# First routed layer of a graph and expert network: rank products between quarters of the shared expert's up products, down products behind the last rank

## What was changed

The up steps are cut into quarters of three matmuls. Steps 0 and 1 stay as they are; then come the transposes of the routing rows, and the up steps 2 to 5 follow with one rank product behind each quarter. The down products stand behind the last of them, and their additions on VectorE behind the computation of the places.

```diff
-            def shared_up(j):
+            def shared_up(j, between=lambda q: None):
                 m, hf = j // 2, j % 2
                 if j >= 2:
                     pe.wait_ge(s_sact, j - 1)
-                for n in range(2):
-                    for k in range(KD):
+                for q in range(4):
+                    for p_ in range(3 * q, 3 * q + 3):
+                        n, k = p_ // KD, p_ % KD
                         mm = pe.matmul(bank(4 + 2 * (j % 2) + n), SW[n][:, k, m * P:(m + 1) * P], LT[:, k, hf * NH:(hf + 1) * NH], start=(k == 0), stop=(k == KD - 1))
-                mm.then_inc(s_sg_mm, 1)
+                    if q == 3:
+                        mm.then_inc(s_sg_mm, 1)
+                    between(q)
+
+            def ranks(n):
+
+                t, k = n // 2, n % 2
+                if n >= 2:
+                    pe.wait_ge(s_rank, n - 1)
+                for hf in range(2):
+                    mm = pe.matmul(bank(2 * (n % 2) + hf), rowsT[0:NX, 1 + k, t * P:(t + 1) * P], rowsT[0:NX, 0, hf * 512:(hf + 1) * 512], start=True, stop=True)
+                mm.then_inc(s_rr_mm, 1)
             logits(0, LT, LG, lambda: shared_up(0))
-            for j in range(1, 6):
-                shared_up(j)
+            shared_up(1)
             pe.wait_ge(s_rt_in, 1)
...
             mm.then_inc(s_rt_mm, 1)
-            pe.wait_ge(s_rt_ev, 3)
+            for j in range(2, 6):
+                def between(q):
+                    n = (j - 2) * 4 + q
+                    if n == 0:
+                        pe.wait_ge(s_rt_ev, 3)
+                    ranks(n)
+                shared_up(j, between)
             pe.wait_ge(s_sact, 6)
             for n in range(2 * NT):
-
-                t, k = n // 2, n % 2
-                if n >= 2:
-                    pe.wait_ge(s_rank, n - 1)
-                for hf in range(2):
-                    mm = pe.matmul(bank(2 * (n % 2) + hf), rowsT[0:NX, 1 + k, t * P:(t + 1) * P], rowsT[0:NX, 0, hf * 512:(hf + 1) * 512], start=True, stop=True)
-                mm.then_inc(s_rr_mm, 1)
-
                 t, hf = n // 2, n % 2
                 if n >= 4:
                     pe.wait_ge(s_so_ev, n - 3)
```

On ScalarE the Silu of steps 2 to 5 moves behind the three copies of the routing rows. On VectorE:

```diff
+            shared_act(0)
+            shared_act(1)
             dve.wait_ge(s_tri, 1)
             for n in range(2 * NT):
...
                 dve.wait_ge(s_rr_mm, n + 1)
                 r_ = psum[:, 2 * (n % 2):2 * (n % 2) + 2, :].rearrange("p a b -> p (a b)")
                 sync()
-                step(dve.tensor_scalar(rjunk, r_, rk[:, 1, k, t:t + 1], 0.0, ALU.is_gt, ADD, accum_out=rk[:, 4, k, t:t + 1]))
-                sync()
                 if n:
                     dve.wait_ge(s_rank, n)
+                step(dve.tensor_scalar(rjunk, r_, rk[:, 1, k, t:t + 1], 0.0, ALU.is_gt, ADD, accum_out=rk[:, 4, k, t:t + 1]))
+                sync()
                 dve.scalar_tensor_tensor(rjunk, r_, rk[:, 1, k, t:t + 1], earlier[:, N - P - t * P:2 * N - P - t * P], ALU.is_equal, MULT,
                                          accum_out=rk[:, 9, k, t:t + 1]).then_inc(s_rank, 1)
-                dve.wait_ge(s_rank, n + 1)
+                if n % 4 == 3:
+                    shared_act(2 + n // 4)
+            dve.wait_ge(s_rank, 2 * NT)
+            for k in range(2):
+                step(dve.tensor_tensor(rk[:, 10, k], rk[:, 4, k], rk[:, 9, k], ADD))
...
+            dve.tensor_copy(rk[:, 11, 1], rk[:, 10, 0]).then_inc(s_idx, 1)
+            for n in range(2 * NT):
                 t, hf = n // 2, n % 2
                 x_ = XN[:, t, hf * HD:(hf + 1) * HD]
                 dve.wait_ge(s_so_mm, n + 1)
                 dve.tensor_tensor(x_, bank(4 + n % 4, HD), x_, ADD).then_inc(s_so_ev, 1)
```

More of the change, by code:

```diff
@@ L1409, in _, with shared_silu @@
             router_exp(0)
-            for j in range(6):
+            def shared_silu(j):
                 act.wait_ge(s_sg_mm, j + 1)
@@ L1414, in _ @@
                 act.activation(SG[:, j % 2, :], bank(4 + 2 * (j % 2)), ACT.Silu).then_inc(s_ssilu, 1)
+            shared_silu(0)
+            shared_silu(1)
             for j in range(3):
@@ L1418, in _ @@
                 act.activation(rowsT[0:NX, j, :], psum[0:NX, b0:b0 + 2, :].rearrange("p a b -> p (a b)"), ACT.Copy).then_inc(s_rt_ev, 1)
+            for j in range(2, 6):
+                shared_silu(j)
             def expert(e, reuse):
@@ L2009, in _, with shared_act @@
             dve.tensor_tensor(rt[:, 4], rt[:, 8], rt[:, 9], ADD).then_inc(s_rt_in, 1)
-            for j in range(6):
+            def shared_act(j):
                 m, hf = j // 2, j % 2
@@ L2020, in _ @@
                 sync()
+                if n:
+                    dve.wait_ge(s_rank, n)
                 step(dve.tensor_scalar(rjunk, r_, rk[:, 1, k, t:t + 1], 0.0, ALU.is_gt, ADD, accum_out=rk[:, 4, k, t:t + 1]))
                 sync()
-                if n:
-                    dve.wait_ge(s_rank, n)
                 dve.scalar_tensor_tensor(rjunk, r_, rk[:, 1, k, t:t + 1], earlier[:, N - P - t * P:2 * N - P - t * P], ALU.is_equal, MULT,
                                          accum_out=rk[:, 9, k, t:t + 1]).then_inc(s_rank, 1)
-                dve.wait_ge(s_rank, n + 1)
[L2028 to L2031, removed]
+                if n % 4 == 3:
+                    shared_act(2 + n // 4)
+            dve.wait_ge(s_rank, 2 * NT)
             for k in range(2):
@@ L2044, in _ @@
             dve.tensor_copy(rk[:, 11, 1], rk[:, 10, 0]).then_inc(s_idx, 1)
+            for n in range(2 * NT):
+                t, hf = n // 2, n % 2
+                x_ = XN[:, t, hf * HD:(hf + 1) * HD]
+                dve.wait_ge(s_so_mm, n + 1)
+                dve.tensor_tensor(x_, bank(4 + n % 4, HD), x_, ADD).then_inc(s_so_ev, 1)
             def expert(e):
```

## The computation

```python
def _L0_ffn_ref(x, Wr, w1, w3, w2, s1, s3, s2):      # 8 experts, top 2, capacity 320
    logits = flat @ Wr
    probs = jax.nn.softmax(logits, axis=-1)
    topk_p, topk_i = jax.lax.top_k(probs, TOP_K)
    topk_p = topk_p / jnp.clip(topk_p.sum(-1, keepdims=True), 1e-09)
    ...
    score = jnp.where(assigned, w_tok, -jnp.inf)
    order = jnp.argsort(-score, axis=1)[:, :capacity]
    ...
    dispatch = flat[order]
    gate = jax.nn.silu(jnp.einsum('ech,ehi->eci', dispatch, w1))
    up = jnp.einsum('ech,ehi->eci', dispatch, w3)
    expert_out = jnp.einsum('eci,eih->ech', gate * up, w2)
    expert_out = expert_out * weight_sel[..., None]
    routed = routed.at[order.reshape(-1)].add(expert_out.reshape(-1, h))
    shared = jax.nn.silu(flat @ s1) * (flat @ s3) @ s2
    return (routed + shared).reshape(b, s, h)
```

## Where the time went without the edit

| | |
|---|---|
| time, median of 3 runs | 3608.96 us (3606.57 to 3610.87) |
| the profiled execution: time, span | 3607.89 us, 3606.2 us |
| TensorE matmul busy | 3274.7 us, 91% |
| VectorE busy | 1631.7 us, 45% |
| ScalarE busy | 1128.6 us, 31% |
| GpSimd busy | 1031.8 us, 29% |
| chain that ended last, by engine | PE 74%, DVE 15%, ACT 5% |
| up products of this layer (L1050) | 1755.8 to 1818.6 us |
| first rank product, first matmul of the experts | 1823.56 us, 1923.15 us |

### Its profile

How to read it: one execution, slowest core, us unless ns; L and a number is a source line. 1 busy time by engine, 2 the same in 40 slices (tenths; PEclk the granted TensorE clock), 3 DMA queues, 4 the chain that set the end, 5 groups by cost and what they waited for, 6 DMA issues and landing times.

```text
span 3606.2 us, 38307 instructions
## 1 busy us (share of the span) xinstructions
PE 3274.7 (91%) x15329; PEld 2698.0 (75%) x15329; DVE 1631.7 (45%) x2486; ACT 1128.6 (31%) x1588; POOL 1031.8 (29%) x551
## 2 busy tenths in 40 slices
PE   3999992999999999998996998699999999999967
PEld 3998882777778888874443555588889999999955
DVE  8448888888976766636150000422122111211131
ACT  1224443555556565632101112311112211221112
POOL 5750002567676767720001000201101111111100
PEclk9999996999999999999997999799999999999978
DMA  3433225233333444320206332421111111111056
GB/s 100 126 117 110 71 62 188 89 98 108 102 104 111 143 144 138 98 97 0 79 0 216 123 127 79 140 75 36 35 41 55 56 46 41 50 45 44 14 199 245
DMA packets 203292, 338.36 MB, mean 94 GB/s; under 512 B 20971, under 2 KB 149159, under 8 KB 202226
## 3 DMA queue, kind: packets, MB, share of 16 engines
q1 hardware_dynamic: 140658, 282.51, 23.3%
q10 hardware_dynamic: 54272, 36.18, 3.2%
q0 software_dynamic: 8192, 17.32, 1.5%
HBM read 266.03 MB, written 71.57 MB: 94 GB/s over the span
## 4 chain that ended last, share of the span: by engine, by line
PE 74%; DVE 15%; ACT 5%; issue 3%; DMA 2%; POOL 1%; SPq 0%; ACTq 0%; DVEq 0%; POOLq 0%
PE psum L874 17%; PE psum L849 8%; PE psum L1142 6%; PE psum L1143 6%; PE psum L1144 6%; PE psum L1163 6%; PE psum L1162 6%; PE psum L1099 5%; DVE junk L1744 3%; PE psum L953 2%; PE psum L955 2%; PE psum L954 2%; PE psum L1050 2%; DVE PMf L1771 2%; PE psum L894 1%
## 5 line engine op out<-in xcount | busy, mean ns | idle before, releaser
L828 POOL TENSOR_TENSOR RWl<-RWr,RWh 128x1152 fp32r<-128x1152 f32 (+2 forms) x48 | 140.9, 2959 | 1258.1 <-ACT RWh L1446 1258.1
L1142 PE MATMUL psum<-RWh,HTh 128*128 128x384 f32 (+1 forms) x1216 | 428.7, 353 | 0.0
L1143 PE MATMUL psum<-RWl,HTh 128*128 128x384 f32 (+1 forms) x1216 | 421.2, 346 | 0.0
L1144 PE MATMUL psum<-RWh,HTl 128*128 128x384 f32 (+1 forms) x1216 | 420.6, 346 | 0.0
L1162 PE MATMUL psum<-Yh,AF 128*128 128x384 f32 (+2 forms) x1152 | 400.4, 348 | 0.0
L1163 PE MATMUL psum<-Yl,AF 128*128 128x384 f32 (+1 forms) x1152 | 400.1, 347 | 0.0
L754 POOL TENSOR_TENSOR HBl<-HBr,HBh 128x1024 fp32r<-128x1024 f32 x96 | 242.7, 2529 | 275.0 <-ACT HBh L1308 275.0
L874 PE MATMUL psum<-PMh,HBh 128*128 128x512 f32 x768 | 306.0, 398 | 0.3 <-DVE PMl L1783 0.3
L874 PE MATMUL psum<-PMl,HBh 128*128 128x512 f32 x768 | 300.0, 391 | 0.0
L874 PE MATMUL psum<-PMh,HBl 128*128 128x512 f32 x768 | 299.9, 390 | 0.0
L2079 DVE TENSOR_TENSOR Yl<-psum,Yh 128x384 fp32r<-128x384 f32 (+1 forms) x144 | 83.4, 580 | 421.1 <-ACT Yh L1466 421.1
(11 more groups left out here) (290 smaller groups left out, 6129.2 us busy)
## 6 DMA issues: line engine op xcount, KB each, us to landing
HBr<-hs_d SPq DMA_DIRECT2D x96, 512.0 KB, 3.4
W2r<-in_L_gnn_W_dram SPq DMA_DIRECT2D x96, 384.0 KB, 3.2
EW<-in_L_ffn_w_dram SPq DMA_DIRECT2D x24, 1152.0 KB, 9.1
hs_d<-HS ACTq DMA_DIRECT2D x64, 384.0 KB, 2.7
W1r<-in_L_gnn_W_dram SPq DMA_DIRECT2D x16, 1152.0 KB, 7.4
AR<-adj_d SPq DMA_DIRECT2D x18, 1024.0 KB, 6.0
GW<-in_L_ffn_w_dram SPq DMA_DIRECT2D x16, 1152.0 KB, 9.4
disp_d<-zero SPq DMA_DIRECT2D x28, 384.0 KB, 4.1
```

Of the source, the lines that this page charges most:

```text
L1142: pe.matmul(o_, lh, rh, start=(k == 0), stop=False)
L1143: pe.matmul(o_, lh, rl, start=False, stop=False)
L1144: mm = pe.matmul(o_, ll, rh, start=False, stop=(lay > 0 and k == FT[lay] - 1))
```

## Timing with the edit

New time over old: 0.9908, so faster.

| | before | after |
|---|---|---|
| time, median of 4 runs | 3608.18 us (3606.57 to 3610.87) | 3573.52 us (3571.87 to 3577.14) |
| ratio, 95% interval | | 0.9908 (0.9894 to 0.9923) |
| profiled execution: time, span | 3607.89 us, 3606.2 us | 3577.14 us, 3575.4 us |
| TensorE matmul busy | 3274.7 us | 3268.7 us |
| VectorE busy | 1631.7 us | 1631.9 us |

The kernel is 34.7 us faster by the medians, and 0.92% by the ratio. VectorE is as busy as before, and TensorE nearly (15301 of its matmuls are recorded, against 15329, so a few are missing): no work was saved, only idle time and time at a low clock. The profiled execution of after was the slowest of its four, 3.6 us over their median, so the two traces differ by 30.8 us only.

A forecast was written before the change was run, and what follows sets the result against it. TensorE was taken to bound the kernel until the last down product, then the unfinished routing. From 3608.96 us, 31 for the earlier first expert and 3 for the clock came off: 3575 us, range 3567 to 3584.

The forecast's parts named there:

- The predicted 31 us for this term: Ahead of the first expert: with down products run under the scatters, the first expert starts 31 us earlier.
- The clock: In the first expert: without the long idle time, most of the loss at granted clocks 0.50 and 0.87 returns, 3 us.
- 4.5 us for a quarter of an up product with its rank product: Interleaved up steps: 2.6 us for the quarter plus 1.92 for the rank make each of sixteen periods, with TensorE setting the pace.
- not at 1856.5: End of the interleaved part: sixteen periods end near 1853, and the last activation product near 1856.5 us.
- 1 us off for fewer switches between kinds of products: TensorE's work before the first expert: fewer switches between kinds of products save 1 us.
- predicted 3.5: Ahead of the moved down products: TensorE newly waits 3.5 us for the last activation product.
- one copy of rows hidden: TensorE's work before the first expert: a copy of rows is now hidden, which saves 1 us.
- the predicted 1892 for the first expert: TensorE's own chain before the first expert: 1890 + 3.5 - 1 - 1, plus 0.8 for the last addition, ends at 1892.
- the dispatch end near 1889: Scatters and load of the rows before the first expert: a latency of 29.5 us behind the places ends near 1889.
- places at 1859.5: Routing after the last rank: the places are complete near 1859.5 us, 34 us earlier than before.
- The two chains: Ahead of the first expert: TensorE's own work, ending at 1892, and the dispatch, near 1889, end nearly together.
- The way to the other side: Through the experts: without the pause the clock falls from 0.92 to 0.82, 40 us more, 3615 us; slower was given 0.02.

## Afterwards

### Why the prediction was right

**Main cause.** The prediction said that TensorE's idle time ahead of the first expert would be filled with the down products. In the kernel before, TensorE stood idle for 33.21 us ahead of the first expert: the ranks ended together with the down products, and only then could the places be computed (2.7 us), the rows be scattered and loaded (29.5 us). The change lets the last rank end before the sixteen down products, and the 32.92 us of down products now run beside the scatters. The first expert starts 30.3 us earlier. The test: with the whole change in place but the places computed behind the additions, the idle time came back (32.13 us) and the time was 3606.55 us against 3607.66 of the kernel before: no gain. The predicted 31 us for this term held.

**The clock.** The prediction gave 3 us to the clock that falls in the idle time (0.50 for 6 us behind it). The first expert went from 41.6 to 38.4 us, 3.2 less, at a granted clock of 0.96 against 0.86. That the idle time did it is shown by the kernel before with 36 matmuls added in its idle time: its first expert took 36.7 us at a clock of 1.00. The Trainium skill, page "TensorE: Matmul & The Clock Gate", section "What's actually happening", says that the low level is the default and that activity lifts it; by that rule the trace agrees here (0.50 behind the 33.21 us of idle time, 1.00 behind the added matmuls). The loss was thus 4.9 us in all, and the change got 3.2 of it back: the clock of the changed kernel is still 0.76 from 1898 to 1905 us. Why is open. TensorE waits 0.65 us for the last addition shortly before, but this wait alone does not decide it: in the run with the down products moved and one full matmul added behind each rank product TensorE waited the same 0.65 us, and the first expert took 36.7 us at a clock of 1.00. The prediction had no row for the share that comes back, so the mechanism was right, and that 3 us met 3.2 is in part luck.

**The sum.** 30.3 and 3.2 make 33.5 of the 34.7 us between the medians. The other 1.2 are not assigned; the runs of one kernel differ by more. The two profiled executions lie 30.8 us apart: the 33.5, and 1.8 in the seven later experts, less 1.6 ahead of the change and 2.9 behind the experts, where the work is the same.

**Terms that were off, by their signs against each other.** The times of the changed kernel are given here with the 1.6 us taken off by which its trace is late, except in the rows shown.

The prediction took 4.5 us for a quarter of an up product with its rank product. It measured 4.68: each quarter took 2.77 us and not 2.58, 0.19 us more for each of the sixteen. So the last activation product ended at 1859.2 us, not at 1856.5.

The prediction took 1 us off for fewer switches between kinds of products. The interleaved part cost 3.0 us more by its switches, and the down products in one piece took 1.2 less (32.92 against 16 x 2.13), so 1.8 more in all. With the clock at 1.00 the down products follow each other every 1.94 us (four steps of VectorE's additions, 1886.06 to 1893.80 in its own trace), which makes 3.0 less and not 1.2. The rest was lost to the clock: a wait of 3.31 us for the last activation product stands ahead of the down products, and behind it the granted clock was 0.51 for 3.5 us, and then 1.00 (the third number from the end of each row):

```profile
1861.00:1864.50 3.50, 3.50 (x6) 1.83 (x7) 2.04 (x18) 0.00 (x0) 0.24 (x1) 0.51 0.00 0
1865.00:1893.00 28.00, 28.00 (x89) 16.47 (x88) 8.14 (x15) 0.00 (x0) 14.98 (x16) 1.00 0.61 237
```

Half of 3.5 us is a loss of some 1.7, by estimate. Neither it nor its match in the kernel before was in the prediction: there the first down product took 3.77 us in place of 2.13, at a clock of 0.76 from 1823 to 1830 us, behind the transposes of the routing rows and two copies that TensorE waited for. After the change the clock in that place is 1.00. One low stretch went and another of about the same size came. That they cancel is luck.

The waits were as predicted (3.31 for the last activation product, predicted 3.5; one copy of rows hidden, 1.1). Together the predicted 1892 for the first expert became 1892.9.

The prediction let the dispatch end near 1889, with places at 1859.5. The places came at 1861.8, 2.3 later, and the rows at 1890.0, as their load was 1.2 us quicker than in the kernel before. The two chains ended 2.8 us apart, predicted were 3.

Two readings of rows in the prediction were inexact, and nothing hangs on them: VectorE read the last rank from 1887.85 us on (1889.18 is its second pass), and the 326 us of all eight experts had a mean clock of 0.91 (0.92 is that of the later seven).

**What the two halves are worth.** With only the down products moved, and the up products in one piece, the first expert started 12.8 us earlier and the time was 3588.95 us: 18.7 us of gain. With the interleaving and the down products behind it, but late places: nothing. So the interleaving is worth nothing while the places wait for the down products, and on top of the early places it is worth 15.4 us by the medians (3588.95 against 3573.52), 17.5 us of earlier start by the traces. It is worth more than expected, as rank products without other work between them ran at a clock of 0.50 and took 52.93 us, where 43 were expected with VectorE setting the pace; between quarters of up products they cost 16 x (1.91 + 0.19) = 33.6. The prediction argued the change as a whole and didn't need this split; what was expected of the split before its run, a start 22 us earlier, missed by 9 us for that reason.

**The way to the other side.** The prediction feared that without its pause TensorE's clock would fall through the experts. It didn't: over the seven later experts it is 0.93, against 0.92.

### What to carry to other kernels

Where an engine idles for a latency (here scatter, then load), look for its own work that doesn't depend on it and stands ahead only by the order of the program; but the other engines' order must follow too, since one misplaced block (the places behind the additions on VectorE) gave the whole gain back. Here the small rank products were best put between products of 128 rows, both for the wait and for the clock (33.6 us against 52.9), and each switch and back cost 0.19 us, which speaks for few large pieces. Write down the two chains that meet at the new bound: here they ended 2.8 us apart, so a shorter dispatch alone should bring nothing more. Count the waits that a new order makes, too: one of 3.31 us had a low clock of 3.5 us behind it.

### What the runs showed of the hardware

- **A busy TensorE can be held at the low clock.** Rank products contract over 8 rows. When they followed each other, TensorE was busy 47.00 of 47.00 us and the granted clock was 0.50 (1.2 GHz). With one product of 128 rows and 512 columns behind each, it was busy 65.00 of 65.00 us, again at 0.50. With three such products behind each (the change), or with three of 384 columns (the kernel before, 1830 to 1888 us), it was 1.00 (2.4 GHz). At the start of the ranks the clock had fallen in the kernel before too (0.76 from 1823 to 1830 us), but there it rose again among them; in the two runs at 0.50, where the down products stood behind the ranks, it did not. Nothing between one and three full products was tried. The Trainium skill, page "TensorE: Matmul & The Clock Gate", section "What's actually happening", sets the clock by how busy TensorE has been. By that these busy stretches would have run at the high level, so here the measurement decides: being busy was not enough.
- **The clock's losses in the experts come and go by themselves.** The time between the starts of the loads for successive experts, which is an expert's length, took several values. SyncE's timeline of the kernel before, from the load for the third expert on, and below it the last three such loads of the kernel before with 36 matmuls added in its idle time:

```profile
1965.02 1.80 SPq L610 DMA_DIRECT2D EW<-in_L_ffn_w_dram  x3
2003.97 1.57 SPq L610 DMA_DIRECT2D EW<-in_L_ffn_w_dram  x3
2044.46 1.57 SPq L610 DMA_DIRECT2D EW<-in_L_ffn_w_dram  x3
2085.07 1.57 SPq L610 DMA_DIRECT2D EW<-in_L_ffn_w_dram  x3
2125.74 1.57 SPq L610 DMA_DIRECT2D EW<-in_L_ffn_w_dram  x3
2166.45 1.56 SPq L610 DMA_DIRECT2D EW<-in_L_ffn_w_dram  x3
```

```profile
2078.95 1.57 SPq L610 DMA_DIRECT2D EW<-in_L_ffn_w_dram  x3
2118.10 1.57 SPq L610 DMA_DIRECT2D EW<-in_L_ffn_w_dram  x3
2155.86 1.56 SPq L610 DMA_DIRECT2D EW<-in_L_ffn_w_dram  x3
```

  The same code took 39.0, 40.5, 40.6, 40.7 and 40.7 us in the first (the steps from one start to the next), and 39.2 and then 37.8 at the end of the second. The length goes with the granted clock of the same stretch, here the first two steps of the first and the last two of the second:

```profile
1965.02:2003.97 38.95, 36.71 (x128) 22.61 (x126) 1.46 (x3) 6.74 (x16) 0.00 (x0) 0.96 0.40 142
2003.97:2044.46 40.49, 37.90 (x128) 23.14 (x126) 1.47 (x3) 6.74 (x16) 0.00 (x0) 0.92 0.38 136
```

```profile
2078.95:2118.10 39.15, 36.59 (x128) 22.49 (x126) 1.46 (x3) 6.73 (x16) 0.00 (x0) 0.96 0.39 141
2118.10:2155.86 37.76, 35.20 (x128) 21.68 (x126) 1.46 (x3) 6.76 (x16) 0.00 (x0) 1.00 0.41 146
```

  The seven later experts together took 279.7 to 285.0 us over all six traces, in no order that follows from the edits. This may be a part of the spread between runs (3598.3 to 3610.3 us for the kernel before) and of the 1.2 us that stay unassigned; what sets it was not tried.
- **The load of the rows was slower where another load came close behind it.** Its last part landed 5.4, 4.8 and 4.5 us after its issue where the load of the second expert's weights was issued some 1.5 us behind the rows (the kernel before, the change with late places, the kernel before with matmuls in its idle time), and 4.2, 4.2 and 3.9 us after it where that load came 4.8 us or more behind (the change, only the down products moved, and that with a matmul added behind each rank product). No run changed this alone.
